# Slot-embedding norms at listed steps, other orders on three engines, and later waits for low weight halves in a cross-attention and mixture-of-experts kernel

### What is the reference?

```python
def _L0_xattn_ref(x_q, x_k, x_v, mask_mat, Wq, bq, Wk, bk, Wv, bv, Wo, bo):
    q = (x_q @ Wq + bq).reshape(b, sq, 16, 64).transpose(0, 2, 1, 3)
    k = (x_k @ Wk + bk).reshape(b, sk, 16, 64).transpose(0, 2, 1, 3)
    v = (x_v @ Wv + bv).reshape(b, sk, 16, 64).transpose(0, 2, 1, 3)
    s0 = jnp.einsum('bhqd,bhkd->bhqk', q, k) / math.sqrt(64)
    s0 = jnp.where(mask_mat, NEG, s0)
    s1 = jnp.einsum('bhqk,bhkd->bhqd', softmax(s0), v)
    return s1.transpose(0, 2, 1, 3).reshape(b, sq, 1024) @ Wo + bo

def _L0_ffn_ref(x, ...):                       # 16 experts of 64 slots
    x = _layernorm(x, norm_g, norm_b)
    se = _layernorm(slot_embeds, slot_g, slot_b) * scale
    logits = jnp.einsum('bnd,esd->bnes', x, se)
    dispatch = softmax(logits, axis=1)         # over the tokens
    combine = softmax(logits over all slots)
    slots = jnp.einsum('bnd,bnes->besd', x, dispatch)
    gate = gelu(slots @ Wg + bg)
    eout = (gate * (slots @ Wu + bu)) @ Wd + bd
    return combine @ eout

# x: (2, 1024, 256); ctx: (2, 154, 256)
x = x + _L0_xattn_ref(_layernorm(x), ctx, ctx, mask, ...)
x = x + _L0_ffn_ref(_layernorm(x), ...)
```

### What was edited?

The norms of the slot embeddings are placed by a list, `NORM_AT`: each stands before the query projection of the step whose number it has. Before, those numbers were 18, 19, 20, 21, 23 for SA and 24 to 31 for SB; now they are 18, 19, 20, 22, 23 and 24, 26, 27, 28, 30, 31, 31, 31. The three tables of shifts get many more entries. On TensorE, the key projections (K) and the query projections (Q) of the first steps wait for the high half of their weight piece at first, and for the low half only before the pass that reads it; K takes its passes in the other order, with the low half of the weights last.

```diff
--- before.py
+++ after.py
@@ -57,17 +57,33 @@
 
 STEP = "R1 S00 S01 PV0 T0 LN R0 PV1 Q0 XN S10 Q1 T2 S11 T1 xT0 Y0 xT1 Y1"
 LATER_DVE = {
-    "R": 3.5, "PV": 1, "S10": -2, ("seT", 2): 15, ("S", 31, 0, 0): -4, ("N2", 2): 3.5, ("Q", 31, 0): -2,
-    ("N2", 1): -4, ("SB", 5): -4, ("PV", 31, 1): -5, ("SB", 4): -4,
+    ("XN", 0): -2, ("LN", 0): -3, "R": 3.5, "T": 0.5, "SB": 2, "SA": 1.5, "PV": 1, "XN": -1, ("K", 4): -2,
+    "xT1": -1, "S10": -2, ("split", WQ, 0): 3, ("K", 3): -1, ("warm", 2): 1, ("K", 1): -1, ("K", 7): 1,
+    ("split", WQ, 2): -2, ("zeros", 3): 2, ("XB", 0): -2, ("split", WK, 2): -3, ("mask",): 1, ("K", 2): -1,
+    ("zeros", 0): 2, ("cT", 1): -1, ("split", WV, 1): -3, ("split", WO, 0): 1, ("seT", 2): 15,
+    ("S", 31, 0, 0): -4, ("N2", 2): 3.5, ("Q", 31, 0): -2, ("N2", 1): -4, ("SB", 5): -4, ("PV", 31, 1): -5,
+    ("SB", 7): 0, ("SB", 4): -4,
 }
 LATER_ACT = {
-    "S": 3.5, "PV0": -1, "S01": 4.5, ("split", WV, 0): 3, ("split", WK, 2): -6, ("S", 30, 0, 0): -2.5,
+    "S": 3.5, "Q": 0.5, "seT": -1, "T": 0.5, "PV0": -1, "S10": 4.5, "S01": 4.5, "T1": -0.5, "Y0": -3,
+    ("XB", 0): 1, "LN": -1, "xT0": -1, "T0": -1.5, "xT1": -2, ("K", 0): -1, ("split", WK, 1): 1, ("K", 7): 1,
+    ("split", WQ, 1): -1, ("split", WQ, 2): 1, ("xT", 0, 1): 2, ("split", WV, 0): 3, ("warm", 2): 2, ("bias",): 2,
+    ("split", WO, 1): -2, ("K", 4): -1, ("zeros", 0): -2, ("zeros", 2): -2, ("V", 0, 1): 2, ("cTt",): -2,
+    ("VT", 0): -2, ("LN", 0): -1, ("zeros", 1): 4, ("split", WK, 0): 1, ("split", WK, 2): -6, ("cT", 0): -2,
+    ("V", 1, 1): -1, ("split", WO, 0): 2, ("seT", 5): 3.5, ("S", 30, 0, 0): -2.5, ("T", 30, 1): -3.5,
     ("T", 31, 1): 4.5,
 }
-LATER_POOL = {("split", WV, 0): 3}
+LATER_POOL = {
+    "R1": 1, "SA": -0.5, "S10": -1, "T1": 5, "Q0": 1, "SB": -4, ("zeros", 0): -3, "PV1": 3, "Q1": 1, "XN": -3,
+    "xT1": -0.5, "T0": 2, "Y1": -2, ("XB", 0): 2, ("split", WV, 0): 3, ("xT", 0, 0): 1, ("bias",): 1,
+    ("K", 1): -3, ("K", 2): -1, ("warm", 2): 2, ("split", WK, 2): -3, ("cT", 0): -2, ("split", WK, 1): 2,
+    ("V", 1, 1): 5, ("cTt",): -2, ("VT", 1): -4, ("K", 0): -1, ("mask",): -2, ("XN", 0): -2, ("K", 3): 1,
+    ("split", WV, 1): -3, ("SA", 4): 1, ("split", WO, 1): 1,
+}
 N2_AT = 25
 YA_AT = {(0, 0): 24, (1, 0): 21, (0, 1): 34, (1, 1): 33}
 A_LATE = 3
+NORM_AT = (18, 19, 20, 22, 23, 24, 26, 27, 28, 30, 31, 31, 31)
 NX = 4
 
 
@@ -219,7 +235,7 @@
     head = attention[:last_q + 1]
     norms = [("SA", k) for k in range(ST // 2 + 1)] + [("SB", t) for t in range(ST)]
     for k, ev in enumerate(norms):
-        head.insert(head.index(("Q", GROUPS // B * QUADS + 2 + k + (k >= ST // 2), 1)), ev)
+        head.insert(head.index(("Q", NORM_AT[k], 1)), ev)
     tail = tail[:N2_AT] + [("N2", i) for i in range(NX)] + tail[N2_AT:] + [("x2T", 0)]
     tail = [ev for at, own in enumerate(tail)
             for ev in [("Ya", j, c) for (j, c), before in YA_AT.items() if before == at] + [own]]
@@ -1405,9 +1421,13 @@
                 p = ev[1]
                 dst = bank(ev)
                 if ev == FIRST_K:
-                    wait_used(pe, LAST_CT)
-                pe.wait_ge(split_low[WK][piece_of(WK, p)], 1)
-                for n, (s, m) in enumerate(PASSES):
+                    wait_high(pe, LAST_CT)
+                pe.wait_ge(split_high[WK][piece_of(WK, p)], 1)
+                for n, (s, m) in enumerate(LEFT_LAST):
+                    if ev == FIRST_K and m == 1:
+                        wait_used(pe, LAST_CT)
+                    if s == 1:
+                        pe.wait_ge(split_low[WK][piece_of(WK, p)], 1)
                     for k in range(KD):
                         ins = pe.matmul(dst[:, 0:B * SK], wk[s][:, k, p * P:(p + 1) * P],
                                         cT[m][:, k].rearrange("p b s -> p (b s)"),
@@ -1443,8 +1463,10 @@
                 dst = bank(ev)
                 wait_high(pe, last_xT(g))
                 if n <= QUADS:
-                    pe.wait_ge(split_low[WQ][piece_of(WQ, p)], 1)
+                    pe.wait_ge(split_high[WQ][piece_of(WQ, p)], 1)
                 for r, (s, m) in enumerate(PASSES):
+                    if n <= QUADS and s == 1:
+                        pe.wait_ge(split_low[WQ][piece_of(WQ, p)], 1)
                     if m == 1:
                         wait_used(pe, last_xT(g))
                     for k in range(KD):
```

### What did one profiled run look like?

One profiled execution on the slowest core, in us unless ns is written; L12 is line 12 of the kernel. 1 busy time (PEld: TensorE's weight loads), 2 busy tenths in 40 slices (PEclk: granted clock), 3 DMA queues, 4 the chain that ended last, 5 costly groups with the idle time before them and its releaser, 6 DMA issues.

```text
span 541.1 us, 11967 instructions
## 1 busy us (share of the span) xinstructions
PE 530.7 (98%) x3896; PEld 500.2 (92%) x3896; DVE 433.7 (80%) x1305; ACT 404.9 (75%) x1098; POOL 305.5 (56%) x327
## 2 busy tenths in 40 slices
PE   7999999999999999999999999999999999999997
PEld 4889999999999999999998888999988888899997
DVE  6787878787887979989788998798699888865453
ACT  5879969596896968779574555788978889766562
POOL 6674654544545455554448877786468999910000
PEclk9999999999999999999999999999999999999999
DMA  7635000000020000000001343250288888525551
GB/s 263 176 83 182 3 1 2 2 2 1 4 96 2 2 2 0 4 0 2 2 1 75 160 174 138 81 200 1 79 270 280 268 298 301 179 81 168 181 175 60
DMA packets 34901, 54.11 MB, mean 100 GB/s; under 512 B 3997, under 2 KB 21497, under 8 KB 34713
## 3 DMA queue, kind: packets, MB, share of 16 engines
q1 hardware_dynamic: 34841, 53.36, 29.7%
HBM read 40.54 MB, written 10.49 MB: 94 GB/s over the span
## 4 chain that ended last, share of the span: by engine, by line
PE 87%; DVE 5%; ACT 2%; DMA 2%; issue 2%; POOL 1%; SPq 0%; DVEq 0%; ACTq 0%; POOLq 0%
PE ps L1596 9%; PE ps L1381 9%; PE ps L1369 9%; PE ps L1563 8%; PE ps L1621 8%; PE ps L1473 7%; PE ps L1511 7%; PE ps L1451 7%; PE ps L1643 4%; PE ps L1488 4%; PE ps L1513 4%; PE ps L1655 3%; DMA wvo_raw<-in_L_xattn_Wo_dram 1%; PE ps L1626 1%; PE ps L1412 1%
## 5 line engine op out<-in xcount | busy, mean ns | idle before, releaser
L897 ACT ACTIVATE expo<-expo,nmin 128x154 f32<-128x154 f32 x256 | 106.5, 422 | 17.9 <-DVE nmin L1147 17.8
L1147 DVE CUSTOM_DVE_ANT_0 expo<-ps,maskb 128x154 f32<-128x154 f32 x256 | 68.1, 312 | 13.5 <-PE ps L1473 13.4
L735 POOL TENSOR_TENSOR prob_t<-expo,prec 128x104 f32<-128x104 f32 x64 | 24.2, 379 | 88.9 <-DVE prec L1158 88.8
L738 POOL TENSOR_TENSOR prob<-expo,prec 128x512 f32<-128x512 f32 x64 | 68.1, 1064 | 0.0
L1167 DVE TENSOR_TENSOR pT_low<-ps,pT_high 128x512 fp32r<-128x512 f32 (+1 forms) x96 | 57.2, 596 | 6.1 <-ACT pT_high L911 5.7
L1473 PE MATMUL ps<-kbd,qT_high 128*128 128x308 f32 x256 | 61.1, 322 | 0.0
L800 POOL TENSOR_TENSOR w_gu_low<-w_raw,w_gu_high 128x1024 fp32r<-128x1024 f32 x17 | 50.3, 2964 | 16.2 <-ACT w_gu_high L847 16.1
L815 ACT ACTIVATE oT_high<-ps,bqv_c 128x256 fp32r<-128x256 f32 x64 | 29.9, 467 | 28.7 <-PE ps L1513 28.1
L911 ACT CAST pT_high<-ps 128x512 fp32r<-128x512 f32 (+1 forms) x96 | 48.9, 510 | 2.1 <-PE ps L1488 2.1
L897 ACT ACTIVATION_READ_ACCUMULATOR expo<-expo,nmin 128x1 f32 x256 | 49.8, 194 | 0.0
L1473 PEld LDWEIGHTS ps<-kbd,qT_high 128*128 128x128 f32 x256 | 39.8, 190 | 0.2
(11 more groups left out here) (241 smaller groups left out, 1765.0 us busy)
## 6 DMA issues: line engine op xcount, KB each, us to landing
logits_dram<-lsb SPq DMA_DIRECT2D x16, 512.0 KB, 2.6
w_raw<-in_L_ffn_Wg_dram SPq DMA_DIRECT2D x16, 512.0 KB, 4.2
w_raw<-in_L_ffn_Wu_dram SPq DMA_DIRECT2D x16, 512.0 KB, 4.6
w_raw<-in_L_ffn_Wd_dram SPq DMA_DIRECT2D x16, 512.0 KB, 4.8
lraw<-logits_dram SPq DMA_DIRECT2D x13, 512.0 KB, 3.8
out_dram<-gate SPq DMA_DIRECT2D x16, 128.0 KB, 2.2
kbd<-keys SPq DMA_DIRECT2D x12, 154.0 KB, 2.8
wvo_raw<-in_L_xattn_Wv_dram SPq DMA_DIRECT2D x2, 512.0 KB, 7.0
```

Source lines behind the costliest of these rows:

```text
L738: pool.tensor_tensor(prob[:, n % 2, :, heads, :], expo[:, n % 2, pp, :, :, 0:P], prec[:, n % 2, pp].unsqueeze(3).to_broadcast([P, 2, 2, P] ...
L897: ins = act.activation(row, row, ACT.Exp, scale=-1.0, bias=nmin[:, n % 2, pp, j, h:h + 1], accum_out=psums[:, n % 2, pp, j, h:h + 1])
L1147: ins = dve.tensor_tensor_reduce(out=expo[:, n % 2, pp, j, h, :], in0=ps[:, s % NS, h * SK:(h + 1) * SK], in1=maskb[:, (2 * (n // QUADS) + ...
```

### How long did it take before?

| | before |
|---|---|
| time, median of 3 | 543.88 us (542.81 to 549.72) |
| the profiled execution's own time | 542.93 us |
| its span | 541.1 us |
| TensorE (PE) busy | 530.7 us, 98% |
| VectorE (DVE) busy | 433.7 us, 80% |
| ScalarE (ACT) busy | 404.9 us, 75% |
| GpSimd (POOL) busy | 305.5 us, 56% |
| TensorE's share of the chain that ended last | 87% |

### What was predicted before the run?

TensorE was taken to bound the kernel, busy 530.7 of 541.1 us. The terms summed as 543.9 - 0.7 + 0.9 = 544.1 us, shaded to 543.8 us, range 542.2 to 546.0.

### What happened to the run time?

The kernel now needs 0.89% more time.

| | before | after |
|---|---|---|
| median | 544.08 us (542.81 to 549.72, 14 runs) | 548.89 us (547.46 to 552.49, 14 runs) |
| ratio, 95% interval | | 1.0089 [1.0073, 1.0105] |
| the profiled execution's own time | 542.93 us | 549.1 us |
| span | 541.1 us | 547.3 us |
| TensorE busy | 530.7 us | 533.1 us |

The change costs 0.9%, about 4.8 us.

What follows compares the result with a forecast made beforehand.

Steps and rivals of the forecast that it cites:

- TensorE bounds, and can only win back gaps or get new ones.: Whole kernel: TensorE busy 530.7 of 541.1 us, its work unchanged; only some 10 us of gaps to win, or new ones.
- most of the 10 us of gaps lie in the first 10 us: Start of the kernel: most of TensorE's some 10 us of gaps placed there, before any operand is there.
- Gains of 0.7 us, 0.4 of them from norms moved away from full steps.: First key projections 0.3 us; stretch 244 to 250 losing its norm, with two smaller gaps, 0.4 us; 0.7 us gained.
- The 0.3 us for the later waits: First key projection and another soon after no longer wait for the weights' low half: 0.3 us gained.
- Three norms in the last step: 1.9 us of work more, half of it reaching TensorE, 0.9 us.: Before the last query projection, three norms instead of one: 1.9 us more VectorE work, half through qT_low, 0.9 us lost.
- The room of 2.44 us: VectorE's free time at 262 to 268 us, ahead of the last query projection; norm 5 is pulled forward towards it.
- The wait for qT_low that I took as already there: Before the last query projection: TensorE already waits for qT_low, so half of the added 1.9 us reaches it.
- The other reorderings are shifts of one or two places on engines with a fifth or more of their time free: 0 likely.: Remaining table shifts, free time judged in steady steps: 0 us likely, a few tenths either way.
- The price of a norm, 0.45 + 0.49 = 0.94 us.: VectorE's two passes over the slot embeddings: one slot norm costs 0.94 us.
- The strongest way that the prediction gave to the other side: Three norms fit free VectorE time and earlier shifts close the first 60 us' gaps: about 541.8 us; no separate chance.

Runs made afterwards that it cites:

- the former norm steps: The changed kernel with the former list of norm steps, the rest as changed: 545.99 us, ratio 1.003 [1.0016, 1.0044].
- both as before: The changed kernel with the former list of norm steps and without VectorE's two shifts of the norms: 543.27 us, ratio 0.9986 [0.9973, 0.9999].

### Why was the prediction wrong?

The prediction was 543.8 us, no measurable change; the kernel became slower, 548.89 us against 544.08.

**The main cause** is VectorE time in front of low halves that TensorE waits for. It comes from two parts of the change of about the same size: three norms in the last step (the new list), and the norms and their scaling moved behind one more instruction (the shifts). Both are made large because VectorE's instructions for the norms are held while GpSimd computes the product of the probabilities. The new list of norm steps alone took the kernel before from 543.93 to 547.13 us (+3.2). Taking only the shifts of the norms out of the changed kernel brought 548.89 to 546.51 us (2.4), and with the former list and without these shifts it took 543.27 us, no loss. With all orders as changed, but GpSimd filling that tile with a constant from step 22 on, the kernel took 544.37 us: 4.5 of the 5.6 us went with GpSimd's product, though the list and the shifts were still in. The 1.1 us that stay are mostly the plain work of three norms in one step. The Trainium skill states this in "SBUF — State Buffer", section "Who interferes with whom": an instruction of VectorE with two SBUF inputs contends with one of GpSimd that reads SBUF, not with one that only writes it. These runs agree: passes of up to 1.26 us with the product, at most 0.49 with the fill. The fill is also shorter (0.53 us against 1.04), but that is not what relieves the passes: one that started 0.14 us into a product took 1.19 us, one that started 0.14 us into a fill 0.48.

Lines of the kernel before that bear on the steps below, first a window (start:end us, length; busy us and instructions of TensorE, its weight loads, VectorE, ScalarE, GpSimd; granted clock, DMA), then single instructions (start us, duration us):

```profile
208.00:214.00 6.00, 6.00 (x51) 6.00 (x50) 5.71 (x27) 5.17 (x19) 3.08 (x4) 1.00 0.00 0
...
241.79 1.04 POOL L738 TENSOR_TENSOR prob<-expo,prec 128x512 f32<-128x512 f32 x1
242.27 0.84 DVE L1208 SCALAR_TENSOR_TENSOR se<-se,smv,sg_b 128x256 f32<-128x256 f32 x1
...
244.95 0.41 PE L1473 MATMUL ps<-kbd,qT_low 128*128 128x308 f32 x1 [0.30 <-DVE qT_low L1044]
...
273.10 0.50 PE L1511 MATMUL ps<-pT_high,vm_high 128*128 128x256 f32 x2 [0.22 <-DVE wkq_low L1042]
```

- *"TensorE bounds, and can only win back gaps or get new ones."* Held, though not that most of the 10 us of gaps lie in the first 10 us: before the change 3.5 us did, and 5.0 in the first 64. The steady steps between 71 and 200 us keep their pace to 0.02 us with the new tables; all of the loss that the orders make lies in steps 23 to 31.
- *Gains of 0.7 us, 0.4 of them from norms moved away from full steps.* The direction held for the list alone: it gave back 0.87 us between steps 22 and 29, and TensorE was busy 6.00 of 6 us from 244 to 250 where it had been 5.70. With the shifts in, that stretch still held a norm, at 246.50, whose second pass took 1.15 us. The 0.3 us for the later waits was not separated: everything but the norms together gained 0.7 us (543.93 to 543.27, ratio 0.9986 [0.9973, 0.9999]).
- *Three norms in the last step: 1.9 us of work more, half of it reaching TensorE, 0.9 us.* This is the largest term that failed, mis-sized by four. In that step TensorE fell 3.9 us further behind the kernel before, 0.44 up to its first scores and 3.47 from there to the last. Three things were missing. The room of 2.44 us that I saw between 262 and 268 lies before the step; VectorE is idle there because it waits for TensorE's result and then for ScalarE's high half, and no norm came to lie in it: the first of the three started at 270.36, which is about 268.0 in the time of the kernel before. The other two stood directly between the reciprocal and the low half that TensorE needs next, so nearly all of their time counted. (The wait for qT_low that I took as already there stood at 244.95 us, in another step; in the last one TensorE had waited for wkq_low.) A second norm behind the reciprocal meets GpSimd's product: its first pass took 1.26 us, not 0.45, and with the product replaced by a fill the 3.47 us fell to 1.71. And the granted clock went to a mean of 0.72 in the 6 us from 274 on (the lower of its two levels, 1.2 GHz, for part of them; TensorE stood 2.02 of these us): behind the gap a pair of matmuls took 0.63 us where it takes 0.40. In one trace with the same 2.0 us gap, that of the kernel without the shifts of the norms, the clock stayed, and 2.73 us were lost and not 3.47, so the clock is some 0.74 us of it.
- *"The other reorderings are shifts of one or two places on engines with a fifth or more of their time free: 0 likely."* Wrong for one pair of entries, and the second term that failed. Moving the norms and their scaling up to two places put qT_low between the reciprocal and them. The scaling of sb_b then started inside GpSimd's product and took 1.14 us instead of 0.45, and TensorE lost 0.66 us in that step; in the next, the second pass of a norm did the same (1.15 us instead of 0.48) and TensorE lost 0.68. In all the two shifts cost 2.4 to 2.7 us. The share of free time in steady steps said nothing about it, for the steps with norms are not such steps. Around the first norm VectorE was busy 5.71 of 6 us before the change already. For all other entries together 0 was right within a few tenths, or a little better (the 0.7 us above).
- *The price of a norm, 0.45 + 0.49 = 0.94 us.* That was the median of the rows; the maximum of 0.841 us stood beside it for the first pass and went unread. It was the sign that the pass has no fixed price. Two norms started inside a product before the change already, 0.48 and 0.49 us into it, and their first passes took 0.84 and 0.83 us. The first of them is the one at 242.27 us above.

The strongest way that the prediction gave to the other side was a faster kernel; the danger was on the slower side, in two engines that hold each other up, which no share of busy time shows.

### What carries over to other kernels?

Before an elementwise instruction is moved by even one place, look in the timeline at what GpSimd does at the new start, if both read SBUF: when one kind of instruction shows a wide min to max on one shape, as here, its price may depend on its place, and the median is then no price. Work of VectorE that reads two SBUF tiles and stands behind the instruction that releases GpSimd should either start ahead of GpSimd's or wait until that is done. And when small jobs are collected into one step, charge all of their time to the result that waits behind them, unless idle time of that engine lies between them and that result in its own order; idle time before them in the trace only helps those that are placed ahead of it.

### What did the runs show of the hardware?

- The holding depends on who starts first. With the norm first, its passes take 0.46 and 0.48 us, and GpSimd's instructions are longer (0.51 and 1.24 us instead of 0.36 and 1.04). With the product first, the pass ends 0.28 us after it, however far into the product it started: 0.14, 0.26, 0.40 and 0.48 us in give 1.19, 1.26, 1.15 and 0.84 us. The Trainium skill, "SBUF — State Buffer", section "SBUF: two separate sides", calls it an exclusive lock that whoever starts first holds for the whole instruction. The traces agree that the first one keeps its time. They do not show the other standing still for the whole of it: GpSimd's records grow by 0.15 and 0.20 us where the passes cover 0.30 and 0.33 us of them, and a held pass ends 0.28 us behind the product though it takes 0.46 us by itself. GpSimd's recorded times are rough.
- A VectorE tensor_scalar with one SBUF tensor as input can be held too: the scaling of sb_b took 1.14 us after the change against 0.45 before, and with GpSimd only filling, that of sg_b took 0.77 against 0.35. The Trainium skill ("SBUF — State Buffer", section "Who interferes with whom") counts tensor_scalar among the operations that can use both ports. Both times the 128x104 product ran first, 0.21 us ahead of the scaling, so that product alone does not account for the 0.77 us; the scaling ended 0.14 us after the fill behind it. Why the fill held it and the large product in its place did not is open. The low halves of 256 columns, which read PSUM and one SBUF tile, kept their 0.40 to 0.49 us beside the same products.
- Around a gap of 2.0 us TensorE's granted clock fell in two profiled executions (mean 0.72 from 274 to 280 us) and stayed at 1.00 in a third with the same gap. Over all timed executions of the three kernels with that gap the mean clock was 0.994 to 0.997 in 19 of 23. With a gap of 1.1 us (GpSimd filling), with the former norm steps, or with both as before it was 0.999 or 1.0 in all 28. But the gap is not the only occasion: the kernel before had a mean of 0.996 or 0.997 in 5 of the 31 executions timed beside the experiments, and these took 545.67 to 546.43 us, the others 543.14 to 545.12. Where the clock fell in them was not traced.
